# Folding the values with the output weights straight into attention-column order, in a cross-attention and mixture-of-experts kernel on eight cores

## The chip, the cores and the metric

The kernel runs on one Trainium2 chip as one program on all 8 cores. Each core takes one batch element and one half of its 512 query tokens, so 256 tokens, in two tiles of 128; nothing is exchanged between cores. The time is device microseconds of the slowest core. A core's engines are TensorE (PE, with its weight loads listed as PEld), VectorE (DVE), ScalarE (ACT), GpSimd (POOL) and SyncE (SP), each with a program of its own, tied together by semaphores.

## The reference, cut to what matters

```python
def _L0_xattn_ref(x, context, Wq, Wk, Wv, Wo, bo):   # x (4,512,128), context (4,77,128), H=16, DH=64
    q = (x @ Wq.T).reshape(b, nq, H, DH)
    k = (context @ Wk.T).reshape(b, nk, H, DH)
    v = (context @ Wv.T).reshape(b, nk, H, DH)
    sim = jnp.einsum('bihd,bjhd->bhij', q, k) * SCALE
    attn = jax.nn.softmax(sim, axis=-1)
    out = jnp.einsum('bhij,bjhd->bihd', attn, v).reshape(b, nq, H * DH)
    return out @ Wo.T + bo
...
x = x + _L0_xattn_ref(_layernorm(x, axis=-1), ctx_1024, L0_xattn_Wq, L0_xattn_Wk, L0_xattn_Wv, L0_xattn_Wo, L0_xattn_bo)
x = x + _L0_ffn_ref(_layernorm(x, axis=-1), ...)     # router over 8 experts, top 2, each 128 -> 512 -> 128
```

## The kernel before, in words

All heads' attention columns stand side by side: 16 heads of 77 context rows make 1232 columns, padded to 1280, which are ten chunks of 128 (`NC`). Two neighbouring heads are a pair of 154 columns (`PAIR`), eight pairs in all (`NP`), and four heads (308 columns, `BW`) fill one PSUM bank.

The values are never multiplied by the probabilities alone. For each pair, `v_bd` holds the values as a block diagonal: the 128 partitions are two heads' 64 features, and each head's 77 columns are filled only in its own 64 rows. Its product with the output weights `wa[:, WO]` gives "folded values", of which the attention output is the probabilities' product: attention columns in, 128 model features out.

Before the change this folding has three steps. (1) `fold_values(g)` on PE multiplies, for four groups of two pairs, the output weights as stationary operand with the 154 columns of a pair (L401): the result has model features on partitions and attention columns along the row. (2) `folded(g)` on ACT copies each 308-column bank to `vwt` (L654, four copies). (3) `turn_values(g)` on PE transposes `vwt` chunk by chunk (L468, ten transposes), so that attention columns are on partitions. The three banks are then copied to `vw` by `folded_rows` (L803 on DVE for the first two groups of chunks, L660 on ACT for the third).

Around it, each engine's program is written out by hand, and an engine works strictly in that order. The softmax goes in four half tiles, u = 0 to 3 (token tile u // 2, eight heads each): least score on DVE (L792), subtraction on DVE (`shift`, L796; for u = 0 inside the exponential), exponential on ACT (L641 for u = 0, else L635), sum and reciprocal on DVE (`total`, L809, and `inverse`, L816), scaling on POOL (u = 0, 1, 2; L1012) or DVE (u = 3; `probabilities`, L822). `turn_probabilities(t, g)` transposes a tile's probabilities in three groups of 4, 4 and 2 chunks (L434), `turned(t, g)` on ACT copies them to `pt` (L666), and `project(t)` on PE first adds the residual (L444) and then sums ten products of `pt` and `vw` (L459). Its result goes through the second layer norm (first instruction L742 on DVE) into router and experts.

ACT's order around the change is: four copies of the values into `v_bd` (L649), exponential 1, `folded` 0 to 3, exponential 2, `turned(0, 0)`, exponential 3, `turned(0, 1)`, `folded_rows(2)`, `turned(0, 2)`. DVE's is: total 1, inverse 1, shift 2, shift 3, `folded_rows(0)`, total 2, `folded_rows(1)`, inverse 2, total 3, inverse 3, `probabilities(3)`, the norm's statistics of tile 0. The zeros of `v_bd`, of the padding of `e_sb` and of `vwt` are written by POOL at the start.

An fp32 product on PE stands in the trace as two MATMUL rows, below called passes; an fp32 transpose stands as one.

Of the kernel before, what the change touches and what calls it, by code (L numbers as in the profile page):

```python
# [7 lines left out]
P = 128  # L8
ALU = mybir.AluOpType
ACT = mybir.ActivationFunctionType  # L10
# [5 lines left out]
NK = 77  # L16
# [12 lines left out]
HJ = H * NK  # L29
NC = -(-HJ // P)  # L30
HJP = NC * P
NP = H // 2
PAIR = 2 * NK
BANK_HEADS = 4
BW = BANK_HEADS * NK
NG = H // BANK_HEADS
BANK_PAIRS = BANK_HEADS

HH = H // 2
# [34 lines left out]
VWT_BANKS = (2, 3, 4, 5)  # L74
# [88 lines left out]
def xattn_moe_kernel(nc, x_nat, ctx_t, w_attn, w_ffn, consts, out):  # L163
    with ExitStack() as ctx:
        here = [-(-nc.sbuf_base // 32) * 32]

        def sb(name, shape, dt=F32):
            size = 4
            for n in shape[1:]:
                size *= n  # L170
            offset = here[0]
            here[0] += -(-size // 32) * 32
            assert here[0] <= nc.sbuf_usable_end, (name, here[0], nc.sbuf_usable_end)
            return nc.alloc_sbuf_tensor_at(name, shape, dt, offset=offset)
# [16 lines left out]
        k_bd, v_bd = sb("k_bd", [P, NP, PAIR]), sb("v_bd", [P, NP, PAIR])  # L191
        a_hi, a_lo = sb("a_hi", [P, HJ], R32), sb("a_lo", [P, HJ], R32)
        vwt, vw = sb("vwt", [P, HJP]), sb("vw", [P, HJP])
# [37 lines left out]
        def sem(name):  # L231
            return ctx.enter_context(nc.semaphore(name))
# [11 lines left out]
        v_done, v_read, vwt_done, vwt_read = sem("v_done"), sem("v_read"), sem("vwt_done"), sem("vwt_read")  # L244
# [40 lines left out]
        def block_half(block, bank, half):  # L285
            rows = slice(half * DH, (half + 1) * DH)
            return block[rows, bank * BANK_PAIRS:(bank + 1) * BANK_PAIRS, half * NK:(half + 1) * NK]
# [42 lines left out]
        def _(pe):  # L330
# [62 lines left out]
            def fold_values(g):  # L393

                pe.wait_ge(in_attn[WO][g // 2], 16)

                pe.wait_ge(v_read, 2 if g == 0 else 4)
                if g == 2:
                    scores_read(pe, 1)
                for n in (2 * g, 2 * g + 1):  # L400
                    mm = nc.tensor.matmul(ps[:, VWT_BANKS[g], n % 2 * PAIR:(n % 2 + 1) * PAIR],  # L401
                                          wa[:, WO, n * P:(n + 1) * P], v_bd[:, n, :], start=True, stop=True)
                mm.then_inc(vwt_done, 1)
# [16 lines left out]
            for g in range(NG):  # L420
                fold_values(g)
# [40 lines left out]

            def turn_values(g):

                c0, c1 = GROUPS[g]
                pe.wait_ge(vwt_read, NG // 2 if g == 0 else NG)
                for c in range(c0, c1):
                    mm = nc.tensor.transpose(ps[:, VW_BANKS[g], (c - c0) * P:(c - c0 + 1) * P],  # L468
                                             vwt[:, c * P:(c + 1) * P], ident)
                mm.then_inc(vw_done, 1)  # L470
# [102 lines left out]
            pe.wait_ge(pads_done, 2)  # L573
            turn_values(0)
            turn_probabilities(0, 0)
            turn_values(1)
            turn_values(2)
# [31 lines left out]
        def _(act):  # L609
# [36 lines left out]
            def values(bank):  # L646
                act.wait_ge(v_done, bank + 1)
                for half in range(2):
                    nc.scalar.activation(block_half(v_bd, bank, half), pair_half(V_BANK + bank, half),  # L649
                                         ACT.Copy).then_inc(v_read, 1)  # L650

            def folded(g):
                act.wait_ge(vwt_done, g + 1)
                nc.scalar.activation(vwt[:, g * BW:(g + 1) * BW], ps[:, VWT_BANKS[g], 0:BW],  # L654
                                     ACT.Copy).then_inc(vwt_read, 1)
# [19 lines left out]
            folded(0)  # L675
            folded(1)
            folded(2)
            folded(3)
# [307 lines left out]
        def _(pool):  # L986
# [8 lines left out]
            nc.gpsimd.memset(vwt[:, HJ:HJP], 0.0).then_inc(pads_done, 1)  # L995
# [105 lines left out]
```

## Time and profile before

| what | value |
|---|---|
| runs of the kernel | 70.07, 69.35, 69.99 us; median 69.99 us |
| profiled execution, slowest core (2) | span 69.6 us |
| spans of the eight cores | 66.2 to 69.6 us |
| PE busy | 58.8 us, 85% of the span |
| PEld busy | 54.2 us, 78% |
| DVE busy | 48.0 us, 69% |
| ACT busy | 38.7 us, 56% |
| POOL busy | 24.0 us, 34% |

The page belongs to core 2. The span is counted from the first to the last instruction of that core; the median of the three runs is 0.4 us above it. The time of the profiled execution itself is not listed apart from its span. Busy shares are means over the whole span, so what one stage waits for is read from the timeline of that stage and from the chain of work that ended last.

### The profile page before, as it was taken

How to read it: one execution, taken by the hardware profiler on the slowest of the kernel's cores; microseconds unless marked ns; L12 is line 12 of the kernel's file. 1: busy time of each engine (PE TensorE's matmuls, PEld its weight loads, DVE VectorE, ACT ScalarE, POOL GpSimd, SP SyncE). 2: the span in 40 equal slices, each digit the busy share in tenths (PEclk: the TensorE clock that was granted, in tenths of full speed). 3: DMA queues.
4: the chain of work that ended last, by engine and by line, in shares of the span. 5: the costliest groups of instructions: out<-in, count | busy, mean ns of one | idle time of the engine just before them, and what ended most of it. 6: DMA issues, size and time to landing. Idle time of an engine off the chain costs nothing.

```text
span 69.6 us, 1556 instructions; the slowest of 8 cores (66.2 to 69.6 us)
## 1 busy us (share of the span) xinstructions
PE 58.8 (85%) x394; PEld 54.2 (78%) x394; DVE 48.0 (69%) x107; ACT 38.7 (56%) x95; POOL 24.0 (34%) x30
## 2 busy tenths in 40 slices
PE   1950796599999997999999999499999999998830
PEld 1930794399999996999999999399899799897410
DVE  2500220993569999984235886999999999999960
ACT  0000056224238997926669989679899885564000
POOL 5300003900000066063009341619099363844400
PEclk9999999999999999999999999999999999999999
DMA  0497999999999830000000000000000000000002
GB/s 0 92 183 191 230 353 363 318 312 351 322 334 362 290 127 14 0 5 0 0 0 9 0 0 0 0 0 0 0 9 0 5 0 5 0 0 5 9 0 75
DMA packets 2889, 6.90 MB, mean 99 GB/s; under 512 B 448, under 2 KB 832, under 8 KB 2880
## 3 DMA queue, kind: packets, MB, share of 16 engines
q1 hardware_dynamic: 2448, 6.42, 28.7%
q10 hardware_dynamic: 432, 0.37, 2.8%
q8 instruction: 4, 0.07, 0.4%
q14 instruction: 5, 0.04, 0.2%
HBM read 6.66 MB, written 0.13 MB: 98 GB/s over the span
## 4 chain that ended last, share of the span: by engine, by line
PE 46%; DVE 23%; DMA 13%; issue 7%; ACT 3%; ACTq 1%; DVEq 1%; POOL 1%; POOLq 0%
DMA con<-in_consts 13%; PE ps L459 7%; PE ps L333 6%; PE ps L550 6%; PE ps L335 5%; PE ps L334 5%; PE ps L362 4%; PE ps L434 3%; DVE least L792 3%; PE ps L520 3%; DVE h L935 3%; ACT e_sb L641 3%; DVE h_hi L923 3%; PE ps L569 2%; DVE ssum L809 2%
## 5 line engine op out<-in xcount | busy, mean ns | idle before, releaser
L709 ACT ACTIVATE h<-ps,con 128x256 f32<-128x256 f32 (+1 forms) x40 | 16.3, 432 | 4.4 <-PE ps L335 3.0
L550 PE MATMUL ps<-h,w_raw 128*128 128x128 f32 (+1 forms) x48 | 10.4, 313 | 0.2 <-DVE h L935 0.2
L1012 POOL TENSOR_TENSOR e_sb<-e_sb,rinv 128x616 f32<-128x616 f32 x3 | 3.6, 1216 | 13.4 <-DVE rinv L816 13.4
L333 PE MATMUL ps<-x_hi,w_hi 128*128 128x256 f32 x24 | 8.2, 341 | 0.0
L1005 POOL TENSOR_TENSOR w_lo<-w_raw,w_hi 128x512 fp32r<-128x512 f32 x5 | 7.0, 1393 | 3.5 <-ACT w_hi L616 3.5
L550 PEld LDWEIGHTS ps<-h,w_raw 128*128 128x128 f32 x48 | 7.1, 190 | 1.0 <-issue 0.9
L923 DVE CAST h_hi<-h 128x256 fp32r<-128x256 f32 x16 | 7.6, 486 | 0.1
L990 POOL TENSOR_TENSOR rstd<-var,con 128x1 f32<-128x1 f32 (+1 forms) x3 | 1.8, 602 | 14.4 <-DMA con<-in_consts 9.1
L335 PE MATMUL ps<-x_hi,w_lo 128*128 128x256 f32 x24 | 6.7, 281 | 0.0
L334 PE MATMUL ps<-x_lo,w_hi 128*128 128x256 f32 x24 | 6.7, 280 | 0.0
L621 ACT ACT_TABLE_LOAD x1 | 1.3, 1283 | 9.5 <-PE ps L349 9.5
L929 DVE TENSOR_TENSOR h_lo<-h,h_hi 128x256 fp32r<-128x256 f32 x12 | 6.2, 519 | 0.2
L349 PE MATMUL ps<-ctx_sb,wa 128*128 128x128 f32 x16 | 3.8, 429 | 3.0 <-DMA ctx_sb<-in_ctx_t 3.0
L616 ACT ACTIVATE w_hi<-w_raw 128x512 fp32r<-128x512 f32 x10 | 6.2, 630 | 0.0
L1037 POOL TENSOR_TENSOR acc<-acc,ytmp 128x256 f32<-128x256 f32 x6 | 5.1, 856 | 2.8 <-DVE ytmp L951 2.7
L349 PEld LDWEIGHTS ps<-ctx_sb,wa 128*128 128x128 f32 x16 | 3.5, 330 | 3.3 <-issue 3.3
L1027 POOL TENSOR_TENSOR h_lo<-h,h_hi 128x256 fp32r<-128x256 f32 x4 | 3.5, 886 | 6.7 <-DVE h_hi L923 6.7
L828 DVE TENSOR_TENSOR w_lo<-w_raw,w_hi 128x512 fp32r<-128x512 f32 x5 | 5.6, 1140 | 0.0
L520 PE MATMUL ps<-x,w_raw 128*128 128x128 f32 x32 | 5.6, 285 | 0.0
L362 PE MATMUL ps<-k_bd,wa 128*128 128x154 f32 x16 | 4.7, 471 | 0.7 <-ACT k_bd L621 0.7
L459 PE MATMUL ps<-vw,pt 128*128 128x128 f32 x40 | 5.1, 277 | 0.0
L333 PE MATMUL ps<-h_hi,w_hi 128*128 128x256 f32 x16 | 4.7, 296 | 0.3 <-DVE h_lo L929 0.3
(105 smaller groups left out, 144.1 us busy)
## 6 DMA issues: line engine op xcount, KB each, us to landing
w_raw<-in_w_ffn SPq DMA_DIRECT2D x8, 512.0 KB, 13.8
wa<-in_w_attn SPq DMA_DIRECT2D x8, 256.0 KB, 9.6
con<-in_consts ACTq DMA_DIRECT2D x1, 193.0 KB, 9.3
xin<-in_x_nat ACTq DMA_DIRECT2D x1, 128.0 KB, 6.7
out_t<-acc SPq DMA_DIRECT2D x1, 128.0 KB, 1.7
ctx_sb<-in_ctx_t ACTq DMA_DIRECT2D x1, 38.5 KB, 6.0
```

What stands on the lines that cost most here:

```text
L333: nc.tensor.matmul(o, hi, rhs_hi, start=start, stop=False)
L334: nc.tensor.matmul(o, hi, rhs_lo, start=False, stop=False)
L335: return nc.tensor.matmul(o, lo, rhs_hi, start=False, stop=stop)
L349: mm = nc.tensor.matmul(ps[:, half, n % 4 * P:(n % 4 + 1) * P], wa[:, WK, n * P:(n + 1) * P], ctx_sb[:], start=True, stop=True)
L362: mm = nc.tensor.matmul(ps[:, 4 + g, n % 2 * PAIR:(n % 2 + 1) * PAIR], wa[:, WQ, n * P:(n + 1) * P], k_bd[:, n, :], start=True, stop=True)
L459: mm = nc.tensor.matmul(ps[:, PV_BANKS[t], 0:D], pt[:, c, t * P:(t + 1) * P], vw[:, c * P:(c + 1) * P], start=False, stop=c == NC - 1)
L520: nc.tensor.matmul(o, w_raw[:, e, cols], x2[:, c0:c1], start=True, stop=True).then_inc(up_done, 1)
L550: nc.tensor.matmul(o, w_raw[:, e, FF + k * P:FF + (k + 1) * P], h32[:, r, 0:n], start=k == 0, stop=k == FB - 1).then_inc(down_done, 1)
L616: nc.scalar.activation(high_piece(piece), raw_piece(piece), ACT.Copy).then_inc(w_hi_done, 1)
L709: nc.scalar.activation(h32[:, j % RING, 0:c1 - c0], ps[:, UP_BANKS[j % len(UP_BANKS)], 0:c1 - c0], ACT.Relu, bias=b1_v[:, u:u + 1]).then_i ...
L923: nc.vector.tensor_copy(h_hi[:, r, 0:n], h32[:, r, 0:n]).then_inc(h_hi_done, 1)
L1005: nc.gpsimd.tensor_tensor(low_piece(piece), raw_piece(piece), high_piece(piece).bitcast(F32), ALU.subtract).then_inc(w_lo_pool, 1)
```

## The change

`fold_values` now takes slices of `v_bd` as the stationary operand and the output weights as the moving one, so that the result has attention columns on partitions at once and goes into the banks from which `folded_rows` copies. A chunk of 128 attention columns touches one or two pairs of 154; for that each pair in `v_bd` stands between 128 zero columns on either side (`V_WIDE` = 410 instead of 154), and a slice of 128 that begins outside the pair brings zeros for the columns of the neighbour, which a second product adds into the same place. `folded`, `turn_values`, `vwt` and its padding are gone. Nothing else is in another order.

```diff
+V_PAD = P
+V_WIDE = V_PAD + PAIR + V_PAD
+def pairs_of(c):
+    return [n for n in range(NP) if n * PAIR < (c + 1) * P and (n + 1) * PAIR > c * P]
...
-        k_bd, v_bd = sb("k_bd", [P, NP, PAIR]), sb("v_bd", [P, NP, PAIR])
+        k_bd, v_bd = sb("k_bd", [P, NP, PAIR]), sb("v_bd", [P, NP, V_WIDE])
...
             def fold_values(g):
 
-                pe.wait_ge(in_attn[WO][g // 2], 16)
+                if g == 0:
+                    for half in range(2):
+                        pe.wait_ge(in_attn[WO][half], 16)
 
                 pe.wait_ge(v_read, 2 if g == 0 else 4)
                 if g == 2:
                     scores_read(pe, 1)
-                for n in (2 * g, 2 * g + 1):
-                    mm = nc.tensor.matmul(ps[:, VWT_BANKS[g], n % 2 * PAIR:(n % 2 + 1) * PAIR],
-                                          wa[:, WO, n * P:(n + 1) * P], v_bd[:, n, :], start=True, stop=True)
-                mm.then_inc(vwt_done, 1)
+                c0, c1 = GROUPS[g]
+                for c in range(c0, c1):
+                    pairs = pairs_of(c)
+                    for n in pairs:
+                        at = V_PAD + c * P - n * PAIR
+                        mm = nc.tensor.matmul(ps[:, VW_BANKS[g], (c - c0) * P:(c - c0 + 1) * P],
+                                              v_bd[:, n, at:at + P], wa[:, WO, n * P:(n + 1) * P],
+                                              start=n == pairs[0], stop=n == pairs[-1])
+                mm.then_inc(vw_done, 1)
...
-            for g in range(NG):
-                fold_values(g)
+            fold_values(0)
+            fold_values(1)
+            fold_values(2)
...
-            pe.wait_ge(pads_done, 2)
-            turn_values(0)
+            pe.wait_ge(pads_done, 1)
             turn_probabilities(0, 0)
-            turn_values(1)
-            turn_values(2)
             turn_probabilities(0, 1)
             turn_probabilities(0, 2)
             project(0)
...
             exponentials(1)
-            folded(0)
-            folded(1)
-            folded(2)
-            folded(3)
             exponentials(2)
             turned(0, 0)
             exponentials(3)
...
             nc.gpsimd.memset(v_bd[:], 0.0).then_inc(v_zero, 1)
             nc.gpsimd.memset(e_sb[:, :, HJ:HJP], 0.0).then_inc(pads_done, 1)
-            nc.gpsimd.memset(vwt[:, HJ:HJP], 0.0).then_inc(pads_done, 1)
```

PE's program between the last scores and the first projection, before (one row stands for one product or transpose or for a run of them; the brackets are the semaphores it waits for; L401 folds, L468 transposes folded values, L434 transposes probabilities, L444 and L459 are the projection):

```order
L401 MATMUL ps<-v_bd,wa 128x154 [waits in_attn3_1,v_read,shift_done]
L401 MATMUL ps<-v_bd,wa 128x154
L401 MATMUL ps<-v_bd,wa 128x154 [waits in_attn3_1,v_read]
L401 MATMUL ps<-v_bd,wa 128x154
L468 MATMUL ps<-con,vwt 128x128 [waits pads_done,vwt_read]
L468 MATMUL ps<-con,vwt 128x128 x3
L434 MATMUL ps<-con,e_sb 128x128 [waits shift_done,norm_pool]
L434 MATMUL ps<-con,e_sb 128x128 x3
L468 MATMUL ps<-con,vwt 128x128 [waits vwt_read]
L468 MATMUL ps<-con,vwt 128x128 x3
L468 MATMUL ps<-con,vwt 128x128 [waits vwt_read]
L468 MATMUL ps<-con,vwt 128x128
```

The same place of PE's program now (line numbers of the changed kernel: L415 folds, L450 transposes probabilities, L460 and L475 are the projection):

```order
L415 MATMUL ps<-wa,v_bd 128x128 [waits in_attn3_0,in_attn3_1,v_read]
L415 MATMUL ps<-wa,v_bd 128x128 x6
L415 MATMUL ps<-wa,v_bd 128x128 [waits v_read]
L415 MATMUL ps<-wa,v_bd 128x128 x6
L415 MATMUL ps<-wa,v_bd 128x128 [waits v_read,shift_done]
L415 MATMUL ps<-wa,v_bd 128x128 x2
L450 MATMUL ps<-con,e_sb 128x128 [waits pads_done,shift_done,norm_pool]
L450 MATMUL ps<-con,e_sb 128x128 x3
L450 MATMUL ps<-con,e_sb 128x128 [waits norm_pool]
L450 MATMUL ps<-con,e_sb 128x128 x3
L460 MATMUL ps<-x_bo,con 128x128 [waits shift_done,xbo_done]
L475 MATMUL ps<-vw,pt 128x128 [waits pt_read,vw_dve]
```

Seventeen products of 128 columns stand in one piece ahead of the first transposes of probabilities, where eight products of 154 columns and four of the ten transposes stood; the other six transposes no longer stand between the first and the second group of probabilities.

ACT's program at the same place, before (L635 exponentials, L654 copies of folded values to `vwt`, L666 copies of transposed probabilities to `pt`, L660 the third copy to `vw`):

```order
L635 ACTIVATE e_sb<-e_sb 128x616 [waits shift_done]
L654 ACTIVATE vwt<-ps 128x308 [waits vwt_done] x4
L635 ACTIVATE e_sb<-e_sb 128x616 [waits shift_done]
L666 ACTIVATE pt<-ps 128x4x128 [waits pt_done]
L635 ACTIVATE e_sb<-e_sb 128x616 [waits shift_done]
L666 ACTIVATE pt<-ps 128x4x128 [waits pt_done]
L660 ACTIVATE vw<-ps 128x256 [waits vw_done]
```

And now (L639 exponentials, L665 copies to `pt`, L659 the copy to `vw`):

```order
L639 ACTIVATE e_sb<-e_sb 128x616 [waits shift_done] x2
L665 ACTIVATE pt<-ps 128x4x128 [waits pt_done]
L639 ACTIVATE e_sb<-e_sb 128x616 [waits shift_done]
L665 ACTIVATE pt<-ps 128x4x128 [waits pt_done]
L659 ACTIVATE vw<-ps 128x256 [waits vw_done]
```

The four copies between exponentials 1 and 2 are gone; exponential 3 still stands behind the first copy of transposed probabilities.

## Rows read from the trace of the kernel before

**Rows 1.** The page: its first line, and the chain's shares by engine.

```profile
span 69.6 us, 1556 instructions; the slowest of 8 cores (66.2 to 69.6 us)
...
PE 46%; DVE 23%; DMA 13%; issue 7%; ACT 3%; ACTq 1%; DVEq 1%; POOL 1%; POOLq 0%
```

**Rows 2.** Span and mean granted TensorE clock of two of the cores.

```profile
core 2: 69.6 us, clock 1.000
...
core 6: 67.6 us, clock 0.999
```

**Rows 3.** The chain that ended last: start us, us, what.

```profile
25.95 0.79 DVE e_sb L796
26.75 0.24 issue
26.99 0.63 PE ps L434 x4
...
39.49 0.36 PE ps L493 x4
```

**Rows 4.** Timeline of PE: start us, us, line, operation, [idle before <-releaser].

```profile
23.85 2.26 PE L401 MATMUL ps<-v_bd,wa 128*128 128x154 f32 x16
25.95 0.60 PE L468 MATMUL ps<-con,vwt 128*128 128x128 f32 x4
26.99 0.63 PE L434 MATMUL ps<-con,e_sb 128*128 128x128 f32 x4 [0.44 <-DVE e_sb L796]
27.46 0.82 PE L468 MATMUL ps<-con,vwt 128*128 128x128 f32 x6
28.11 0.82 PE L434 MATMUL ps<-con,e_sb 128*128 128x128 f32 x6
28.77 0.39 PE L444 MATMUL ps<-x_bo,con 128*128 128x128 f32 x2
28.99 2.40 PE L459 MATMUL ps<-vw,pt 128*128 128x128 f32 x20
31.22 1.25 PE L434 MATMUL ps<-con,e_sb 128*128 128x128 f32 x10
```

**Rows 5.** Timeline of ACT in the same stretch.

```profile
22.32 1.77 ACT L649 ACTIVATE v_bd<-ps 64x308 f32<-64x308 f32 x4 [0.19 <-PE ps L389]
...
24.86 1.77 ACT L654 ACTIVATE vwt<-ps 128x308 f32<-128x308 f32 x4
26.83 0.73 ACT L635 ACTIVATE e_sb<-e_sb 128x616 f32<-128x616 f32 x1 [0.19 <-DVE e_sb L796]
27.72 0.60 ACT L666 ACTIVATE pt<-ps 128x512 f32<-128x512 f32 x1 [0.16 <-PE ps L434]
28.21 0.71 ACT L635 ACTIVATE e_sb<-e_sb 128x616 f32<-128x616 f32 x1
28.82 0.59 ACT L666 ACTIVATE pt<-ps 128x512 f32<-128x512 f32 x1
29.30 0.38 ACT L660 ACTIVATE vw<-ps 128x256 f32<-128x256 f32 x1
29.57 0.39 ACT L666 ACTIVATE pt<-ps 128x256 f32<-128x256 f32 x1
```

**Rows 6.** Timeline of DVE in the same stretch.

```profile
29.37 0.74 DVE L809 TENSOR_REDUCE ssum<-e_sb 128x8 f32<-128x616 f32 x1
...
30.52 0.95 DVE L822 TENSOR_TENSOR e_sb<-e_sb,rinv 128x616 f32<-128x616 f32 x1
31.49 0.30 DVE L742 BATCH_NORM_STATS2 stats<-ps 128x6 f32<-128x128 f32 x1
```

**Rows 7.** Timeline of POOL at the start.

```profile
1.05 1.12 POOL L993 MEMSET v_bd<- 128x1232 f32 x1 [0.36 <-POOLq L1054]
...
11.51 0.71 POOL L990 TENSOR_TENSOR rstd<-var,con 128x2 f32<-128x2 f32 x1 [9.14 <-DMA con<-in_consts]
```

**Rows 8.** The page's DMA issues: KB each, median us from issue to landing.

```profile
wa<-in_w_attn SPq DMA_DIRECT2D x8, 256.0 KB, 9.6
```

More of the change, by code:

```diff
@@ L73 @@
 V_BANK = 2
-VWT_BANKS = (2, 3, 4, 5)
 VW_BANKS = (2, 3, 4)
@@ L188, in xattn_moe_kernel @@
         x_bo = sb("x_bo", [P, NT, D])
-        k_bd, v_bd = sb("k_bd", [P, NP, PAIR]), sb("v_bd", [P, NP, PAIR])
+        k_bd, v_bd = sb("k_bd", [P, NP, PAIR]), sb("v_bd", [P, NP, V_WIDE])
         a_hi, a_lo = sb("a_hi", [P, HJ], R32), sb("a_lo", [P, HJ], R32)
-        vwt, vw = sb("vwt", [P, HJP]), sb("vw", [P, HJP])
+        vw = sb("vw", [P, HJP])
         e_sb = sb("e_sb", [P, NT, HJP])
@@ L243, in xattn_moe_kernel @@
         a_done, a_hi_done, a_lo_done = sem("a_done"), sem("a_hi_done"), sem("a_lo_done")
-        v_done, v_read, vwt_done, vwt_read = sem("v_done"), sem("v_read"), sem("vwt_done"), sem("vwt_read")
+        v_done, v_read = sem("v_done"), sem("v_read")
         vw_done, vw_act, vw_dve = sem("vw_done"), sem("vw_act"), sem("vw_dve")
@@ L283, in pair_half, with block_half @@
             return ps[rows, bank, :].rearrange("p (n j) -> p n j", j=P)[:, :, 0:NK]
-        def block_half(block, bank, half):
+        def block_half(block, bank, half, left=0):
             rows = slice(half * DH, (half + 1) * DH)
-            return block[rows, bank * BANK_PAIRS:(bank + 1) * BANK_PAIRS, half * NK:(half + 1) * NK]
+            return block[rows, bank * BANK_PAIRS:(bank + 1) * BANK_PAIRS, left + half * NK:left + (half + 1) * NK]
         def score_banks(u):
@@ L461, in project @@
                 mm.then_inc(pv_done, 1)
[L463 to L470, printed above, removed]
             def turn_x2(t):
@@ L648, in values @@
                 for half in range(2):
-                    nc.scalar.activation(block_half(v_bd, bank, half), pair_half(V_BANK + bank, half),
+                    nc.scalar.activation(block_half(v_bd, bank, half, V_PAD), pair_half(V_BANK + bank, half),
                                          ACT.Copy).then_inc(v_read, 1)
[L652 to L655, printed above, removed]
             def folded_rows(g):
```

## The prediction

> **What bounds the kernel now.** I read the chain of work that ended last first. Nearly half of it is PE [rows 1], and in the stretch of the change it reads: DVE's subtraction for half tile 2 from 25.95 us, 0.24 us of issue, then PE from 26.99 us, and PE is also what the chain runs over at 39.49 us, where the router's logits are formed [rows 3]. The reader is to see that from 26.99 us on a delay of PE is a delay of all that follows. PE's own timeline says the same: one idle piece of 0.44 us ahead of the first transposes of probabilities, and then groups that begin where the ones before let go [rows 4]. ACT's and DVE's timelines come next, because PE's stream takes `pt` and `vw` from them: the question for each copy is how long before PE's need it ends [rows 5, 6]. The cores last: core 2 is 2.0 us longer than core 6 at the same mean clock [rows 2]. The other cores show the same order with the same idle piece, so the slowest core stands for all.
>
> **The unit prices.** From starts to starts on PE [rows 4]: a pass of the folding with 154 columns costs (25.95 - 23.85) / 16 = 0.131 us. A pass of the projection, 128 columns with another stationary operand for each, costs (31.22 - 28.99) / 20 = 0.1115 us. A transpose costs (28.77 - 27.46) / 12 = 0.109 us. The new products are fp32 with 128 moving columns and a stationary operand that changes every time, so they are two passes each of the projection's kind; I take 0.1115 us. The trace before has no stationary operand that begins at an odd column, so I bound the price by the transpose below, 0.109, and by the 154-column pass above, 0.131.
>
> What the rows show is that going from 154 to 128 columns saves only 0.02 us of 0.13, and that a transpose and a projecting pass cost nearly the same. The Trainium skill, "TensorE: Matmul & The Clock Gate", section "LDWEIGHTS (loading the stationary operand)", has the load take its columns divided by 1.2 in ns, whatever the contraction: an estimate of 107 ns for 128 columns. By that rule alone the 34 new passes would be 3.63 us and the forecast some 0.15 us lower; the measured row is for the same kind of pass, so it decides.
>
> **The PE stream.** The number of products: chunk c covers columns 128c to 128c + 127, and a pair ends at every multiple of 154. Chunks 0, 5 and 9 lie in one pair, the other seven in two, so 3 + 14 = 17 products, 34 passes. They cost 34 x 0.1115 = 3.79 us. They begin at 23.85 us as before, since the last scores end there and the first two copies into `v_bd` (half of the 1.77 us from 22.32) are done by 23.2 us [rows 5]. The second group of chunks needs all four copies, done at 24.09 us; it begins 14 passes in, at 25.41 us. The folding therefore ends at 27.64 us. Ten transposes of probabilities follow without anything between them, 1.09 us, so the projection's first instruction could start at 28.73 us. Before, it started at 28.77 us. Removed are 2.10 us of folding passes, ten transposes of 1.09 us, the idle 0.44 us and some handing over; added are 3.79 us. **The PE stream alone breaks even: -0.04 us.** DVE's subtraction ends at 26.74 us and no longer holds anyone on PE, so the idle 0.44 us goes, filled by passes.
>
> **ACT's four copies.** They took 1.77 us [rows 5], and they are removed. Behind them stands exponential 2, which already waited 0.19 us for DVE's subtraction. DVE began its part at 25.95 us [rows 3] because of its own queue (least score, total, inverse), which the change doesn't touch. So ACT will idle where the copies stood, from 24.86 us until exponential 2 at 26.83 us, and this edit is worth nothing.
>
> **What comes late instead.** The transposes `turn_probabilities(0, 0)` stood ahead of six value transposes and started at 26.99 us; now they start at 27.64 us, behind all the folding. Four transposes last 0.60 us from first start to last end (as the four L468), so they end at 28.24 us. ACT began its copy 0.10 us after that end before (26.99 + 0.63 = 27.62, then 27.72), so `turned(0, 0)` starts at 28.34 instead of 27.72 us and ends, 0.60 us later, at 28.94 us. In ACT's order exponential 3, `turned(0, 1)`, the third copy to `vw` and `turned(0, 2)` queue behind it, each 0.62 us later than before.
>
> Who waits for these:
> - Chunk 0 of the projection. PE could begin it at 28.73 + 2 x 0.1115 = 28.95 us. The copy ends at 28.94. From the end of a producer to PE's first pass it took 0.24 us [rows 3], so the pass starts at 29.18 us, against 28.99 before: +0.19 us.
> - Chunk 4 of the projection needs `turned(0, 1)`. Exponential 3 starts 0.49 us after the copy (28.21 - 27.72), at 28.83; `turned(0, 1)` 0.61 us after that (28.82 - 28.21), at 29.44; it ends 0.59 us later, at 30.03. PE may go on at 30.27 us. It would have reached chunk 4 at 29.18 + 8 x 0.1115 = 30.07. Another 0.20 us.
> - Chunk 8 is reached at 30.27 + 0.89 = 31.16 us. The two last copies start 0.48 and 0.75 us behind `turned(0, 1)` as before [rows 5], so the last ends at 29.44 + 0.75 + 0.39 = 30.58 us. No wait.
> - DVE's total 3. It started at 29.37 us behind its own queue, although exponential 3 had ended at 28.92. Now exponential 3 ends at 28.83 + 0.71 = 29.54, and with a hand-over of 0.10 us total 3 starts at 29.64: +0.27. `probabilities(3)` then ends at 30.52 + 0.27 + 0.95 = 31.74 us, and PE needs it for the second group of transposes of tile 1.
> - PE reaches tile 1 at 30.27 + 12 x 0.1115 = 31.61 us, against 31.22 before, **+0.39 us**, and the second group four transposes later, at 32.05. What DVE gives is usable at 31.74 + 0.24 = 31.98. No wait, with 0.07 us to spare.
> - The norm's statistics of tile 0 began at 31.49 us, 0.10 us behind the projection's end (28.99 + 2.40 = 31.39). They need PE's end plus that, so +0.39 us too.
>
> From there PE, DVE and ACT are all later by the same 0.39 us and in the same order, and nothing with a fixed time catches up with them: the transfers of weights are over long before. I see no slack on the chain up to 39.49 us that would swallow it [rows 3].
>
> **Edits at nothing.** POOL's clearing of `v_bd` goes from 1232 to 3280 columns: 1.12 x 3280 / 1232 = 2.98 us, so it ends at 4.03 us and with the padding before 4.5 us. It is needed by ACT's copies at 22.32 us, and POOL's next work waits for a transfer until 11.51 us [rows 7], so the queue behind it doesn't feel it; without that cover it would cost 1.9 us. The one wait for both halves of the output weights comes 1 us earlier in PE's program than the wait for the second half did: the eight transfers are the first that SP issues and land 9.6 us after issue in the median [rows 8], so the last of them would have to take more than twice that to be missed at 23.85 us. If it did land late, PE would hold all the folding behind it.
>
> **The sum.** -0.04 (stream) + 0.23 (chunk 0) + 0.20 (chunk 4) = +0.39 us. Against the profiled span of 69.6 us that is 70.0 us; the median of the runs is 0.4 us above the span, so against it 69.99 + 0.4 = **70.4 us**, 0.6% slower. A measurement of this kernel can tell about 1% from no change.
>
> **The rivals.**
> A. The hand-overs don't bite: PE finds `pt` ready, and the streams break even, 69.95 us. For it: the margin is small, chunk 0's copy ends just as PE arrives. Against it: the 0.24 us between producer and PE stand in the chain [rows 3], and chunk 4 hangs on three ACT instructions in a row. To lose both waits the folding would have to end 0.43 us earlier, at 0.099 us a pass, which no row shows.
> B. On the other side: a pass with an odd slice of `v_bd` as stationary operand costs what the 154-column pass costs. Then the folding is 34 x 0.131 = 4.45 us, ends at 28.30 us, and the whole sequence above is another 0.66 us later: 69.99 + 0.39 + 0.66 = 71.0 us. It decides from 0.121 us a pass on, where 34 passes cost the 0.3 us that are missing to 1%. The place is the folding group on PE's timeline.
> C. Faster: the freed 1.77 us on ACT are worth something, because ACT and DVE both read PSUM there and DVE's operations ahead of shift 2's end would shorten. If they brought it 0.3 us forward, from 26.74 to 26.44 us, still PE's folding would end at 27.64 us and set the copy. So even then it gives 70.3 us here. A faster time by over 1% needs executions in which no core is as late as core 2: with core 6 as the slowest, 67.6 + 0.4 + 0.4 = 68.4 us [rows 2]. The change has no hand in that, since core 2's lateness is there before 23.85 us.
> D. The change doesn't do what it says, as would be if the scheduler put the groups elsewhere: excluded, since the order is written by hand and PE's list shows 17 products and no transposes of values.
>
> **How the numbers follow.** The forecast (both waits, near 0.11 us a pass) has 0.62, with 70.4 us and a run-to-run scatter as before (69.35 to 70.07, so about 0.35 us either way). Rival A has 0.16, B 0.14, and C with the luck of the slowest core 0.08. The range takes in A less the scatter, 69.6 us, and B, 71.0 us; with the prices' ends that leaves 0.2 out: 69.6 to 71.1 us. Slower by over 1% (over 70.7 us): all of B's 0.14 and an eighth of the forecast, 0.22. Faster by over 1% (under 69.3 us): 0.07. Between them 0.71.
>
> **What the next profile would show.** PE: 34 passes from 23.85 us on (in this core's time) with no idle time inside, and the next group 3.8 us later; no idle piece named after DVE's subtraction; a wait of about 0.2 us ahead of the projection's first pass and another ahead of its ninth, both named after ACT's copies to `pt`; tile 1's transposes 0.4 us later against the start of the folding (7.76 instead of 7.37 us behind it). ACT: idle for 2.0 us ahead of exponential 2, which itself starts no earlier; `turned(0, 0)` 0.6 us later. DVE: total 3 later by 0.3 us. POOL: a first clearing of 3.0 us. I am wrong if the folding takes more than 4.1 us or less than 3.6, if exponential 2 starts earlier, if the projection waits for DVE's `vw`, or if the 0.4 us are given back before the logits.

## The result and the profile after

The changed kernel takes 70.25 us, median of 20 runs (69.75 to 71.06), against 70.0 us for the kernel before in the same rounds (69.11 to 70.87). The ratio is 1.0073, with a 95% interval of 1.0038 to 1.0108: a small loss, clear of zero, of about 0.5 us (0.27 to 0.76 us). In some executions of either kernel the cores of a die take longer at a lower granted clock, and the ratio leaves those out, so it says 0.5 us where the medians of all runs are only 0.25 us apart. 70.4 us had been forecast.

The cores of the profiled execution, with the granted clock: the slowest is now core 1, and it began the folding 1.80 us earlier in its span than core 2 did before (22.05 against 23.85). So no number of one core's span is compared with one of another; what is compared is the distance from the first folding pass.

```profile
core 1: 68.3 us, clock 0.975
core 2: 67.8 us, clock 0.995
core 5: 68.0 us, clock 0.993
```

PE's timeline of the changed kernel on core 1 (start us, us, line, operation). It answers to [rows 4].

```profile
22.05 3.96 PE L415 MATMUL ps<-wa,v_bd 128*128 128x128 f32 x34
25.84 1.25 PE L450 MATMUL ps<-con,e_sb 128*128 128x128 f32 x10
26.93 0.39 PE L460 MATMUL ps<-x_bo,con 128*128 128x128 f32 x2
27.38 2.67 PE L475 MATMUL ps<-vw,pt 128*128 128x128 f32 x20
29.89 1.25 PE L450 MATMUL ps<-con,e_sb 128*128 128x128 f32 x10
...
37.94 0.51 PE L500 MATMUL ps<-con,x 128*128 128x8 f32 x4
```

Read the starts. The 34 passes take 25.84 - 22.05 = 3.79 us, with no idle piece where DVE had held PE. The ten transposes take 1.09 us, the residual 0.22 us (two passes, to 27.15), and then the projection starts at 27.38 us, 0.23 us late. Its 20 passes last 29.89 - 27.38 = 2.51 us where they lasted 2.23. Tile 1 begins 7.84 us behind the first folding pass, against 7.37 us before: +0.47 us. The logits (L500, L493 before) begin 15.89 us behind the first folding pass, against 15.47 before (+0.42 on these cores).

ACT's timeline of the same stretch, in answer to [rows 5]:

```profile
22.35 0.72 ACT L639 ACTIVATE e_sb<-e_sb 128x616 f32<-128x616 f32 x1
25.07 0.72 ACT L639 ACTIVATE e_sb<-e_sb 128x616 f32<-128x616 f32 x1 [1.99 <-DVE e_sb L791]
26.54 0.60 ACT L665 ACTIVATE pt<-ps 128x512 f32<-128x512 f32 x1 [0.75 <-PE ps L450]
27.03 0.71 ACT L639 ACTIVATE e_sb<-e_sb 128x616 f32<-128x616 f32 x1
27.64 0.59 ACT L665 ACTIVATE pt<-ps 128x512 f32<-128x512 f32 x1
```

Exponential 2 has 1.99 us of idling ahead of it, until DVE's subtraction: that is where the four copies were, and the exponential comes 3.02 us behind the first folding pass, 2.98 before. From here on, "at +3.02 us" stands for "3.02 us behind the first folding pass of the same core"; where a delay against another kernel is meant, as the 0.47 us of tile 1, the text says so. The first copy to `pt` then waits for PE and comes at +4.49 us instead of +3.87, with exponential 3 and the second copy behind it.

DVE's and POOL's, in answer to [rows 6] and [rows 7]:

```profile
26.89 0.68 DVE L798 COPY vw<-ps 128x512 f32<-128x512 f32 x1
...
27.84 0.80 DVE L804 TENSOR_REDUCE ssum<-e_sb 128x8 f32<-128x616 f32 x1 [0.15 <-ACT e_sb L639]
28.74 0.20 DVE L811 RECIPROCAL rinv<-ssum 128x8 f32<-128x8 f32 x1
29.04 0.80 DVE L817 TENSOR_TENSOR e_sb<-e_sb,rinv 128x616 f32<-128x616 f32 x1
30.16 0.30 DVE L737 BATCH_NORM_STATS2 stats<-ps 128x6 f32<-128x128 f32 x1 [0.31 <-PE ps L475]
```

```profile
1.06 2.83 POOL L988 MEMSET v_bd<- 128x3280 f32 x1 [0.37 <-POOLq L1048]
...
10.70 0.71 POOL L985 TENSOR_TENSOR rstd<-var,con 128x2 f32<-128x2 f32 x1 [6.70 <-DMA con<-in_consts]
...
27.83 1.22 POOL L1006 TENSOR_TENSOR e_sb<-e_sb,rinv 128x616 f32<-128x616 f32 x1 [2.19 <-DVE rinv L811]
```

DVE's second copy to `vw` ends at 27.57 us, before ACT's second copy to `pt` (27.64 + 0.59 = 28.23 us), so the projection's ninth pass waits for ACT and not for `vw`. DVE's total 3 is at +5.79 us (before +5.52) and now waits for the exponential. The norm's statistics are at +8.11 us (before +7.64) and wait for PE. The clearing takes 2.83 us and ends at 3.89 us; apart from the short clearing of the padding, POOL's next work starts at 10.70 us and waits for a transfer.

For all kernels of this study (e1 to e10 are the experiments of the next section), the distance from the first folding pass in us, worked out from the starts in the traces, each the median of eight cores:

```
kernel                       probs   proj 1   proj 9   tile 1   logits   end
before                        3.14    5.13     6.03     7.37    15.46   45.76
changed                       3.79    5.34     6.43     7.84    15.89   46.23
e1 turn between               3.13    5.14     6.04     7.38    15.43   45.78
e2 before, late turn          3.61    5.16     6.25     7.66    15.76   46.06
e3 direct                     3.79    5.34     6.30     7.64    15.70   46.04
e4 ACT filled                 3.79    5.34     6.43     7.84    15.89   46.21
e5 wide only                  3.14    5.13     6.03     7.37    15.46   45.76
e6 copy first                 3.79    5.34     6.30     7.64    15.88   46.23
e7 hybrid                     3.14    4.92     5.81     7.22    15.28   46.44
e8 direct, turn between       3.12    5.11     6.00     7.34    15.40   45.75
e9 hybrid, shifted            3.16    4.94     5.83     7.24    15.29   45.67
e10 two semaphores            3.14    5.15     6.04     7.38    15.44   45.79
```

"probs" is the first transpose of probabilities, "proj 1" and "proj 9" the first and ninth pass of the projection, "end" the last instruction. Up to "logits" the cores of one kernel lie within 0.1 us of each other, which is much finer than the runs' times, so the table carries most of what follows. At "end" they lie up to 0.7 us apart. The table says nothing of what comes ahead of the folding.

### The profile page after: what moved, and what is told of

Read it like the earlier page. It is cut to its first block, busy times and chain, and to the rows that moved or that the text cites. A ratio compares the mean times of both kernels' runs of the same rounds, so it can differ in the third digit from the quotient of the medians.

```text
span 68.3 us, 1557 instructions; the slowest of 8 cores (66.5 to 68.3 us)
## 1 busy us (share of the span) xinstructions
PE 58.0 (85%) x402; PEld 53.5 (78%) x402; DVE 48.0 (70%) x107; ACT 36.9 (54%) x91; POOL 25.4 (37%) x29
## 3 DMA queue, kind: packets, MB, share of 16 engines
q1 hardware_dynamic: 2448, 6.42, 30.1%
## 4 chain that ended last, share of the span: by engine, by line
PE 58%; DVE 15%; DMA 12%; issue 6%; ACTq 1%; POOL 1%; ACT 1%; DVEq 1%; POOLq 0%
DMA con<-in_consts 12%; PE ps L341 8%; PE ps L475 7%; PE ps L342 6%; PE ps L343 6%; PE ps L557 6%; PE ps L415 6%; PE ps L370 4%; PE ps L450 3%; PE ps L527 3%; DVE h L930 3%; PE ps L397 3%; PE ps L576 3%; DVE rw L906 2%; DVE xn L750 2%
## 5 line engine op out<-in xcount | busy, mean ns | idle before, releaser
L924 DVE TENSOR_TENSOR h_lo<-h,h_hi 128x256 fp32r<-128x256 f32 x12 | 5.7, 472 | 0.2
L475 PE MATMUL ps<-vw,pt 128*128 128x128 f32 x40 | 5.4, 280 | 0.1
L475 PEld LDWEIGHTS ps<-vw,pt 128*128 128x128 f32 x40 | 4.8, 191 | 0.5 <-issue 0.2
L341 PEld LDWEIGHTS ps<-x_hi,w_hi 128*128 128x128 f32 x24 | 4.5, 189 | 0.6
```

What stands on the lines that cost most here:

```text
L341: nc.tensor.matmul(o, hi, rhs_hi, start=start, stop=False)
L475: mm = nc.tensor.matmul(ps[:, PV_BANKS[t], 0:D], pt[:, c, t * P:(t + 1) * P], vw[:, c * P:(c + 1) * P], start=False, stop=c == NC - 1)
L924: nc.vector.tensor_tensor(h_lo[:, r, 0:n], h32[:, r, 0:n], h_hi[:, r, 0:n].bitcast(F32), ALU.subtract).then_inc(h_lo_dve, 1)
```

## The experiments

Each experiment was timed in turn with the kernel before, whose median in those rounds was 69.8 to 69.9 us. The time given is the median of the experiment's runs, and the ratio is to the kernel before in the same rounds.

**e1: the first transposes of probabilities ahead of the last folding group.**

```diff
             fold_values(0)
             fold_values(1)
-            fold_values(2)
...
             turn_probabilities(0, 0)
+            fold_values(2)
             turn_probabilities(0, 1)
```

> Changed kernel with the first four transposes of probabilities moved ahead of the third group of folding products; the same 34 passes, another order. Measured from the first folding pass, tile 1's transposes began at +7.37 us before and +7.84 us in the changed kernel. Theory (the loss is the two copies to pt, late because the transposes stand behind all the folding): the transposes begin at about +3.14 us as before, the two waits ahead of the projection's first and ninth pass vanish, tile 1 begins at +7.33 us, and the time is 0.4 to 0.5 us below the changed kernel, so level with the kernel before (ratio 0.998 to 1.001). Rival (the loss is the PE work of 34 passes): the passes are the same, tile 1 stays at +7.8 us and the ratio at 1.007.

Measured: 69.96 us, ratio to before 1.0049 (1.0007 to 1.0091). PE on core 5:

```profile
22.18 3.29 PE L415 MATMUL ps<-wa,v_bd 128*128 128x128 f32 x28
25.31 0.63 PE L449 MATMUL ps<-con,e_sb 128*128 128x128 f32 x4
25.77 0.83 PE L415 MATMUL ps<-wa,v_bd 128*128 128x128 f32 x6
26.44 0.82 PE L449 MATMUL ps<-con,e_sb 128*128 128x128 f32 x6
27.09 0.39 PE L459 MATMUL ps<-x_bo,con 128*128 128x128 f32 x2
27.32 2.40 PE L474 MATMUL ps<-vw,pt 128*128 128x128 f32 x20
29.55 1.25 PE L449 MATMUL ps<-con,e_sb 128*128 128x128 f32 x10
```

The same 34 passes; no gap ahead of L474, and its 20 passes last 2.23 us again. Tile 1 is at +7.38 us and the logits at +15.43: all of the 0.47 us is back. So the loss within the span is where the transposes stand, not what the products cost. The run's own ratio shows this less clearly: it excludes level by a hair, and its interval overlaps that of the changed kernel's 1.0073. The same order of PE's work was timed twice more, in e8 (0.9996) and e10 (1.0012). Of the distance to before, some 0.08 us, or 0.1%, lie outside the span (e10).

**e2: the position alone, in the kernel before.**

```diff
             turn_values(0)
-            turn_probabilities(0, 0)
             turn_values(1)
             turn_values(2)
+            turn_probabilities(0, 0)
```

> Kernel before, with the other six transposes of folded values moved ahead of the first transposes of probabilities; nothing else, so its products, its four ACT copies and its narrow block diagonal all stay. Theory (position): the transposes of probabilities begin at about +3.7 us instead of +3.14, the copies to pt are late by 0.55 us, two waits of about 0.2 us and a restart each appear at the projection, tile 1 begins at +7.7 to +7.8 us instead of +7.37, ratio 1.005 to 1.007. Rival (the loss comes from the new products): no change, ratio 1.000, tile 1 at +7.37.

Measured: 70.38 us, ratio 1.0044 (0.9985 to 1.0102). PE on core 3:

```profile
23.76 0.60 PE L468 MATMUL ps<-con,vwt 128*128 128x128 f32 x4
24.59 0.85 PE L468 MATMUL ps<-con,vwt 128*128 128x128 f32 x6 [0.23 <-ACT vwt L654]
25.28 1.25 PE L434 MATMUL ps<-con,e_sb 128*128 128x128 f32 x10
26.37 0.39 PE L444 MATMUL ps<-x_bo,con 128*128 128x128 f32 x2
26.82 2.67 PE L459 MATMUL ps<-vw,pt 128*128 128x128 f32 x20
29.33 1.25 PE L434 MATMUL ps<-con,e_sb 128*128 128x128 f32 x10
```

The old products with the new position give the changed kernel's pattern: L459 starts 0.45 us behind L444 instead of 0.22, and lasts 2.51 us, to the hundredth as in the changed kernel. Tile 1 is at +7.66 us, a delay of 0.29 us; that is a little short of the expected 7.7, and less than the changed kernel's 0.47 us because the transposes of probabilities start 0.18 us earlier (+3.61 against +3.79). The ratio alone would not have settled it: its interval holds 1.

**e3: half tile 2's exponentials straight from PSUM, exponential 3 ahead of the copies.**

```diff
-DIRECT = (0,)
+DIRECT = (0, 2)
...
             exponentials(2)
-            turned(0, 0)
             exponentials(3)
+            turned(0, 0)
             turned(0, 1)
...
-            shift(2)
```

> Changed kernel in which half tile 2's exponentials are taken straight from PSUM by ACT (eight of 77 columns, 1.84 us, in the 2 us where ACT idled), without DVE's subtraction, and exponential 3 stands ahead of the first copy to pt. Theory: the wait ahead of the projection's ninth pass goes (the second copy starts right behind the first), the one ahead of its first pass stays at about 0.23 us, since that copy still follows all the folding; tile 1 at +7.55 us, ratio 1.003. If the loss sat in DVE's or ACT's load, tile 1 would come at +7.33 us or earlier; if it sat in the 34 passes, at +7.84 us.

Measured: 70.27 us, ratio 1.0085 (1.0046 to 1.0124). PE and ACT on core 2:

```profile
27.26 0.39 PE L460 MATMUL ps<-x_bo,con 128*128 128x128 f32 x2
27.72 2.47 PE L475 MATMUL ps<-vw,pt 128*128 128x128 f32 x20
30.02 1.26 PE L450 MATMUL ps<-con,e_sb 128*128 128x128 f32 x10
```

```profile
23.39 1.83 ACT L645 ACTIVATE e_sb<-ps,least 128x77 f32<-128x77 f32 x8
25.35 0.72 ACT L639 ACTIVATE e_sb<-e_sb 128x616 f32<-128x616 f32 x1
26.87 1.08 ACT L665 ACTIVATE pt<-ps 128x512 f32<-128x512 f32 x2 [0.80 <-PE ps L450]
```

With exponential 3 out of the way ACT makes both copies in a row, and the ninth pass no longer waits; the first still does, by 0.23 us. Tile 1 is at +7.64 us, not at the 7.55 of the expectation. Of the missing 0.09 us, 0.07 are seen in L475: its 20 passes take 30.02 - 27.72 = 2.30 us, with one wait ahead and none inside, where 20 passes without a wait took 2.23. So a wait costs 0.07 us more than its own length, below called the restart: the first pass behind the wait is followed by the second after 0.18 instead of 0.11 us. The run's ratio is above its expectation of 1.003, its interval too. The 0.28 us at the table's end and the 0.08 us around the span (e10) make 1.005, which the interval holds; what may lie above that has no known cause.

**e4: four copies put back on ACT.**

```diff
             exponentials(1)
+            for n in range(4):
+                nc.scalar.activation(wb[:, 0:NE, :].rearrange("p e t -> p (e t)")[:, n * BW:(n + 1) * BW],
+                                     wa[:, WK, n * BW:(n + 1) * BW] if n < 3 else wa[:, WQ, 0:BW], ACT.Copy)
             exponentials(2)
```

> Changed kernel with four copies of 308 columns put back on ACT between exponentials 1 and 2 (from the attention weights to a buffer that is written later, no use to the result), to see what the removed copies were worth. Theory: nothing, exponential 2 waits for DVE's subtraction either way; tile 1 at +7.84 us and a ratio equal to that of the changed kernel within 0.1 us. Rival (ACT's freed time gave something back): slower than the changed kernel by 0.2 us or more.

Measured: 70.38 us, ratio 1.0059 (1.0016 to 1.0101). ACT on core 2:

```profile
23.54 1.49 ACT L675 ACTIVATE wb<-wa 128x308 f32<-128x308 f32 x4
25.62 0.72 ACT L639 ACTIVATE e_sb<-e_sb 128x616 f32<-128x616 f32 x1 [0.59 <-DVE e_sb L794]
```

The exponential still waits for DVE, and the table is that of the changed kernel within 0.02 us. So ACT's time there is worth nothing. These four copies were from SBUF and 0.37 us each, a little shorter than the ones removed, and so they say nothing of two engines reading PSUM at once (rival C). On that the two kernels' own traces speak: DVE's subtraction for half tile 2 ended 2.88 us behind the first folding pass with the copies beside it and 2.90 us without them (medians of eight cores).

**e5: the padded layout and its clearing alone, in the kernel before.** The edit is `v_bd` at `[P, NP, V_WIDE]`, with the old products reading `v_bd[:, n, V_PAD:V_PAD + PAIR]`.

> Kernel before with the padded block diagonal alone: 410 instead of 154 columns for each pair, a clearing of 3280 columns on POOL, the old products read the middle. Theory (the clearing is hidden and the layout is free): tile 1 at +7.37 us and the end at +45.76 us behind the first folding pass, mean of the cores' spans and the time as before (ratio 1.000 within 0.003). Rival (the wide layout or the longer clearing costs something at the start or around the span, as the reordered kernel's ratio of 1.0049 beside unchanged offsets might say): the offsets stay and the time is 0.2 to 0.35 us above before.

Measured: 69.9 us, ratio 1.0022 (0.9976 to 1.0068). The table has it level with before in every column, so the layout costs nothing from the folding on. The clearing lies ahead of that: it takes 2.83 us here too, and on core 4 POOL then idles 5.94 us for a transfer. The ratio's interval leaves room for 0.7%, but no trace shows where a cost would lie.

**e6: the second copy ahead of exponential 3.**

```diff
             turned(0, 0)
-            exponentials(3)
             turned(0, 1)
+            exponentials(3)
```

> Changed kernel with the second copy to pt ahead of exponential 3 on ACT. Theory (one late ACT queue serves two consumers): the wait at the projection's ninth pass goes (ninth pass at +6.30 us instead of +6.43), but exponential 3 starts 0.6 us later, DVE's total 3 and scaling follow it, and PE waits about 0.5 us ahead of tile 1's second group; the logits at +16.1 to +16.3 us instead of +15.89, ratio 1.010 to 1.013. Rival (exponential 3 has slack that the order wastes): logits at about +15.7 us, ratio 1.004.

Measured: 70.19 us, ratio 1.0041 (0.9986 to 1.0096). PE and DVE on core 4:

```profile
29.81 0.60 PE L450 MATMUL ps<-con,e_sb 128*128 128x128 f32 x4
30.60 0.85 PE L450 MATMUL ps<-con,e_sb 128*128 128x128 f32 x6 [0.19 <-DVE e_sb L817]
31.28 0.39 PE L460 MATMUL ps<-x_bo,con 128*128 128x128 f32 x2
31.51 1.28 PE L475 MATMUL ps<-vw,pt 128*128 128x128 f32 x10
```

```profile
28.45 0.79 DVE L804 TENSOR_REDUCE ssum<-e_sb 128x8 f32<-128x616 f32 x1 [0.64 <-ACT e_sb L639]
29.35 0.20 DVE L811 RECIPROCAL rinv<-ssum 128x8 f32<-128x8 f32 x1
29.65 0.80 DVE L817 TENSOR_TENSOR e_sb<-e_sb,rinv 128x616 f32<-128x616 f32 x1
```

The new wait is where the theory put it, between the first and the second group of tile 1: 30.60 - 29.81 = 0.79 us from group to group instead of 0.44, so 0.35 us and not 0.5. And the logits are at +15.88 us, neither the 16.1 to 16.3 of the theory nor the 15.7 of the rival. Two things had been missed. Exponential 3 came 0.48 us later, not 0.6. And behind the residual of tile 1 there was a pause in both earlier kernels (31.32 - 30.98 = 0.34 us from L460 to L475 in the changed one, 0.23 here) that took up part of the delay. The expected ratio of 1.010 to 1.013 was missed with them. The order of these two ACT instructions is a draw.

**e7: both ways of folding mixed.** Pairs 0 to 6 are folded as before (14 passes of 154 columns, three ACT copies, eight transposes), chunks 8 and 9 by new products, in the place where PE had idled; the residual of tile 1 stands between that tile's first two groups. Three pairs, 462 columns, go into one PSUM bank here, so the 308 columns of `BW` are what the kernel puts into a bank and not what fills it.

```diff
-VWT_BANKS = (2, 3, 4, 5)
+VWT_PAIRS = ((0, 3), (3, 6), (6, 7))
+VWT_BANKS = (2, 3, 5)
...
+            def fold_last_rows():
+                for c, n in ((8, 6), (8, 7), (9, 7)):
+                    at = V_PAD + c * P - n * PAIR
+                    mm = nc.tensor.matmul(ps[:, VW_BANKS[2], (c - 8) * P:(c - 7) * P], v_bd[:, n, at:at + P],
+                                          wa[:, WO, n * P:(n + 1) * P], start=(c, n) != (8, 7), stop=(c, n) != (8, 6))
+                mm.then_inc(vw_done, 1)
...
-            for g in range(NG):
+            for g in range(3):
                 fold_values(g)
+            fold_last_rows()
...
```

> Both ways mixed. Pairs 0 to 6 folded as before (14 passes of 154 columns, three ACT copies of 462, 462 and 154 columns, eight transposes), chunks 8 and 9 by the new products (6 passes), which stand where PE idled 0.44 us for DVE; the residual of tile 1 is added between tile 1's first and second group of transposes, to cover the wait for DVE's scaling of half tile 3. Theory: transposes of probabilities start at +3.14 us as before, four value transposes fewer, 0.2 us net, lie between them and the projection; tile 1 at +7.15 us instead of +7.37, logits at +15.25 instead of +15.46, the end at +45.5 to +45.6, ratio 0.997, the first version below both. Rival (DVE's chain, not PE, is the bound once PE is earlier): tile 1 earlier, but logits at +15.46 us again, ratio 1.000.

Measured: 70.26 us, ratio 1.0071 (1.002 to 1.0122). Up to the logits it does nearly what it should: tile 1 at +7.22 us (expected 7.15) and the logits at +15.28 us (expected 15.25) against +15.46. Then the end is at +46.44 us, 0.7 us later than before. On all eight cores this sits behind DVE's last addition: from its end to the last instruction it takes 2.81 to 3.07 us, where the kernel before takes 2.08 to 2.11. The output's transfer on core 0, between 64 us and the end, by queue and by issue (KB, us to landing):

```profile
q1 hardware_dynamic: 144, 0.13, 8.8%
q8 instruction: 1, 0.02, 1.5%
...
out_t<-acc SPq DMA_DIRECT2D x1, 128.0 KB, 2.4
```

By its name, the kind "instruction" is the fetching of the program's own instructions. The page of the kernel before has 1.7 us for this issue, and there no instruction packet falls between the output's. Here one of 0.02 MB does, on all eight cores; on none of the 88 cores of the other eleven traces does one, and none of these has a tail of over 2.32 us.

**e8: e3 and e1 together.**

> Changed kernel with both cures: half tile 2's exponentials straight from PSUM on ACT, and the first transposes of probabilities ahead of the third folding group. Theory (PE's stream is then gapless and nothing else bounds): tile 1 at +7.33 to +7.38 us, as with the reordering alone, ratio level with it; DVE's relief buys nothing. Rival (DVE still held PE in the reordered kernel): tile 1 at +7.2 us or earlier.

Measured: 70.11 us, ratio 0.9996 (0.9924 to 1.0068). Tile 1 is at +7.34 us, 0.04 us earlier than in e1 on most cores: the estimate for a gapless stream. DVE's relief buys those 0.04 us and nothing else; what bounds this stretch once the transposes stand right is PE's stream.

**e9: e7 with PE's program 16 instructions longer.**

```diff
+            for _ in range(16):
+                pe.wait_ge(warm_zero, 1)
             pe.wait_ge(in_ctx, 16)
```

> The mixed kernel with 16 waits on a semaphore that has long been set, put into PE's program early, where PE waits for the context's transfer anyway. In the mixed kernel the logits came 0.19 us earlier than before, but the tail behind DVE's last addition took 2.81 to 3.07 us instead of 2.08 to 2.11, with one 16 KB instruction transfer among the output's packets. Theory (PE's program reaches the point that fetches its last block just when the output leaves): with 16 instructions more, the fetch comes earlier by some microseconds, the tail is 2.1 us again and the end at +45.6 us behind the first folding pass; ratio 0.996 to 0.999. Rival (the tail has another cause, as the output's buffer or its address): tail 2.8 to 3.1 us, ratio 1.007.

Measured: 69.87 us, ratio 1.0007 (0.9972 to 1.0042). The tail is 2.07 to 2.29 us, 2.1 on five of the cores, and the end at +45.67 us. On core 4, from 64 us on:

```profile
q1 hardware_dynamic: 144, 0.13, 9.0%
...
out_t<-acc SPq DMA_DIRECT2D x1, 128.0 KB, 1.8
```

No instruction packet is left among the output's on any core, and the long tail is gone with it. So the fetch is shown as the cause of the longer tail, as far as one edit can show it. By the table it ends 0.09 us earlier than before and 0.56 us earlier than the changed kernel, but the time is not told apart from that of the kernel before, so I claim no version that beats both.

**e10: e1 with two unused semaphores.** The edit beside e1 is one line, `unused = [sem("unused0"), sem("unused1")]`.

> The reordered changed kernel with two more semaphores allocated and never used, as many as the kernel before had and the change removed. The time less the longest span was 1.54 us in all kernels with vwt's two semaphores and 1.62 to 1.65 us in all without. Theory (what lies around the span depends on which semaphores the program uses): 1.54 us, and the time 0.08 us lower than the reordered kernel's. Rival (it depends on something else that the change took out, such as code length or instructions on POOL): 1.62 us.

Measured: 69.93 us, ratio 1.0012 (0.9969 to 1.0054). Over its 12 runs the time less the longest span is 1.62 us on average, with a standard error of 0.01, as in the changed kernel (1.63); 1.54 in the kernel before. The theory of the semaphores falls. What adds 0.08 us around the span of the seven kernels that lack `vwt` stays open (1.62 to 1.65 us there, 1.53 to 1.55 in the five that have it); it isn't the padded block diagonal or its clearing (e5: 1.53), nor the number of ACT's instructions (e4: 1.65).

## Why the prediction was right, and where it was off

- **Price and number of passes: right.** 34 passes took 3.79 us, the estimate to the hundredth, so rival B is refuted. What the prediction calls an odd column is one that is no multiple of 128: by `at` = 128 + 128c - 154n every slice begins at an even column (256, 102, 230, 76 and so on), and these cost nothing extra; a truly odd one was not measured. The Trainium skill's rule for the load ("TensorE: Matmul & The Clock Gate", section "LDWEIGHTS (loading the stationary operand)"), an estimate of 107 ns for 128 columns, would have given 3.63 us; the trace decides for 0.1115 us a pass.
- **The stream breaks even: right.** The projection's first instruction is at +4.88 us behind the folding's start, forecast 28.73 - 23.85 = 4.88.
- **ACT's four copies at nothing: right**, shown by the 1.99 us of idling and by e4. Rival C, that DVE would come earlier without the copies beside it, is refuted by the subtraction's end, +2.88 us before and +2.90 now.
- **The first wait: right.** The first pass came at +5.34 us, forecast +5.33. Rival A, that the hand-overs don't bite, is refuted by it. That the 0.24 us read at the transposes held here as well has some luck in it: PE waits for two semaphores in a row at both places, and the step from ACT's copy to PE's pass was 0.25 us. Tile 1's first pass waits for one, and there it was 0.14 us (both the same on all eight cores of the changed kernel).
- **The second wait: right in place and end.** The ninth pass came at +6.43 us, forecast 30.27 - 23.85 = 6.42. It was made up otherwise: 0.07 us of restart and 0.13 us of waiting for ACT, not 0.20 us of waiting.
- **Tile 1: the mis-sized term.** Forecast 0.39 us later than before, measured 0.47. The step that was off is "From the end of a producer to PE's first pass it took 0.24 us", taken as the whole price of a wait. The restart of 0.07 us comes on top. After the first wait the second one swallowed that; after the second it stayed. e3 shows the 0.07 us alone.
- **DVE: right.** Total 3 came 0.27 us later, as worked out, and PE didn't wait for the scaling. The scaling took 0.80 us and not 0.95, and tile 1 itself came later, so that the spare time was 0.2 us larger than thought.
- **No slack behind: nearly.** Of the 0.47 us lost at tile 1, 0.43 are left at the logits and 0.47 at the end.
- **The sum.** Forecast 0.4 us more time, measured 0.51 (0.0073 x 70.0): 0.47 in the span and 0.08 around it, which no step had. The two make 0.55, and the ratio's interval of 0.27 to 0.76 us holds it. The direction and the mechanism are confirmed from both sides, by e1, which takes the position back, and e2, which imposes it alone.
- **The base: unharmed by a slip.** The prediction takes the time as 0.4 us above the span. That sets three runs beside a profiled execution that can be none of them. Within one and the same execution the time is 1.54 us above the longest span in the kernel before, so by estimate the profiled one took 69.6 + 1.54 = 71.1 us and was a long one. The forecast adds its 0.39 us to the runs' median and loses nothing by it. Rival C's case with core 6 as the slowest does: it would be 67.6 + 1.54 + 0.4 = 69.5 us and not 68.4, so no time over 1% faster.

## What to carry to other kernels

When a change cuts steps out of a chain, look at what stood between the steps: here the folding's pieces had left room for the transposes that another engine was waiting to copy, and joining them put that copy and all that queues behind it 0.6 us later. That cost 0.47 us, and nothing stood against it, since PE's own stream only broke even. An engine's idle time is worth filling only with work that keeps its neighbours' next inputs on time; e1 gets the changed kernel's loss within the span back with one line moved, and comes out level with the kernel before, not ahead of it. And measure such edits by distances between instructions inside the traces, which here repeat within 0.1 us, where the time of the slowest of eight cores scatters by 1.3 to 1.8 us.

## What the runs showed of the hardware

- A wait in PE's stream of products costs 0.07 us beyond itself: 20 passes take 2.30 us behind a wait and 2.23 us without (e3, e1). Of transposes it costs less: behind the idle 0.44 us of the kernel before, the second comes 0.14 us after the first and the others 0.11. In e7 and e9 the tenth pass of the projection comes 0.175 us after the ninth though the ninth is not late; why is not shown.
- A block of instructions that is fetched while the output leaves delays it: 2.4 us to landing instead of 1.7, and 0.7 to 1.0 us more at the end of the span on every core (e7). Sixteen instructions more on PE moved it away (e9). Small changes of a program's length can so move its end by more than the edit that is being measured.
- DVE's scaling of half tile 3 took 0.95 us before, where its first 0.3 us lay beside POOL's scaling of half tile 2, and 0.80 us in the changed kernel, where POOL had ended (27.83 + 1.22 = 29.05, DVE from 29.04). All kernels with an overlap of 0.3 us have 0.95 us, all without one 0.80. But in e2 the overlap is 0.13 to 0.15 us on seven cores and the scaling still takes 0.80 us, so the time does not simply follow the overlap, and the cause is not shown.
- The time around the span was about 1.54 us in five kernels and 1.62 to 1.65 us in seven, for a reason that stays open.
